# A CIN tower's lead-in: one-step scratch write, finer first pieces, 128-row dense contract, fewer gathers in front, reordered transfers

### Which function is being tuned?

```python
e = stack([tbl_f[ids[:, f]] for f in range(39)], axis=1)    # 1024 x 39 x 16
x0 = xk = e
for idx, (W, b) in enumerate([(w0, b0), (w1, b1), (w2, b2)]):   # W: 39 x fields of xk x 128
    z = relu(einsum('bhd,bkd,hks->bsd', x0, xk, W) + b[None, :, None])
    if idx != 2:
        xk = z[:, :64, :]; direct.append(z[:, 64:, :])
    else:
        direct.append(z)
h = concatenate([sum(concatenate(direct, axis=1), axis=-1), dense_ctx], axis=1)  # 256 + 16
h = maximum(h @ W_top1 + b_top1, 0); h = maximum(h @ W_top2 + b_top2, 0)
y = h @ W_top3                                               # 1024 x 1
```

### What does the change do?

Tile 0's rows and their three repeats are written to the scratch from SBUF in three DMAs, where a store and then a DMA from DRAM to DRAM did it. Tile 0's right side comes in four pieces (1, 2, 2 and 2 chunks) in place of two, with quad 0's copies between them, and VectorE's first product is cut alike. The dense operands keep their 16 rows of data but stand in buffers of 128 rows that are set to zero first, and the contract runs over all 128. ScalarE copies the left of tile 0 before it takes the first dense banks. 24 gathers in place of 30 are made before the first period. On the SyncE queue the quads of the next tile stand between the store, repeat, sides and copies of the tile after it, and the top weights are loaded after period 1's copies. Waits are recounted to fit.

```diff
-PAIR_PIECES = (0, 4)
 PIECES = [(0, 4), (4, SPREAD)]
+FIRST_PIECES = [(0, 1), (1, 3), (3, 5), (5, SPREAD)]
...
-AHEAD = 3
+FIRST_GATHERS = 24
...
-        dense_sb = hidden1[0:DENSE, :, :].rearrange("p m n -> p (m n)")
-        top1_dense_sb = hidden2[0:DENSE, :, :].rearrange("p m n -> p (m n)")
+        dense_sb = hidden1[:, :, :].rearrange("p m n -> p (m n)")
+        top1_dense_sb = hidden2[:, :, :].rearrange("p m n -> p (m n)")
...
+        def pieces(k):
+            return FIRST_PIECES if k == 0 else PIECES
+
+        def pieces_done(k):
+            return len(FIRST_PIECES) + len(PIECES) * (k - 1) if k > 0 else 0
...
+        def store_first(queue):
+
+            queue.wait_ge(s_gathered[0], 16 * GATHERS)
+            whole, rest = divmod(FIELDS * SAMPLES, GATHERS)
+            piece, turn = GATHERS * DIM, FIELDS * COLS
+            rows = gathered[:, 0, :, :].rearrange("p g d -> p (g d)")
+            flat = rows_of(0, 0, SCRATCH_ROWS)
+            queue.dma_start(bass.AP(flat.tensor, flat.offset, [[piece, whole], [turn, REPEATS], [1, piece]]),
+                            rows[0:whole, :].unsqueeze(1).broadcast_to([whole, REPEATS, piece])).then_inc(s_first_rows, 16)
+            queue.dma_start(bass.AP(flat.tensor, flat.offset + whole * piece, [[piece, 1], [turn, REPEATS], [1, rest * DIM]]),
+                            rows[whole:whole + 1, 0:rest * DIM].unsqueeze(1).broadcast_to([1, REPEATS, rest * DIM])).then_inc(s_first_rows, 16)
+            queue.dma_start(bass.AP(flat.tensor, flat.offset + REPEATS * turn, [[piece, GATHER], [1, piece]]), rows).then_inc(s_first_rows, 16)
...
+        def copy_quads(queue, k, first, end, a, done):
+
+            half = COPIES // 2
+            mine = x0c[k, first:end, half * a:half * (a + 1), :]
+            start = rows_of(k, field_of(first, a, 0), SCRATCH_ROWS)
+            if first == 0:
+                rows = bass.AP(start.tensor, start.offset, [[0, half], [COLS if a == 0 else TURNED_STEP * COLS, QUAD], [1, COLS]])
+                queue.dma_start(mine[0].rearrange("n (r c) -> n r c", r=QUAD), rows).then_inc(done, 16)
+            else:
+                rows = bass.AP(start.tensor, start.offset, [[0, half], [2 * QUAD * COLS, end - first], [1, QUAD * COLS]])
+                queue.dma_start(mine.rearrange("q n c -> n q c"), rows).then_inc(done, 16)
+
+        def copy_first(queue, first, end, done):
+            for a in range(2):
+                copy_quads(queue, 0, first, end, a, done)
+
+        def copy(queue, k):
+            for a in range(2):
+                copy_quads(queue, k, 0, 1, a, s_copied[k % 4])
+                copy_quads(queue, k, 1, QUADS, a, s_copied[k % 4])
...
         def first_sides(queue):
 
-            queue.wait_ge(s_repeated[0], 16)
+            queue.wait_ge(s_first_rows, 3 * 16)
             load_left(queue, 0, s_first_left)
-            for n, (a, b) in enumerate(PIECES):
+            for n, (a, b) in enumerate(FIRST_PIECES):
+                if n == 2:
+                    copy_first(queue, 0, 1, s_first_copied)
                 load_right(queue, 0, a, b, s_first_right[n])
+            copy_first(queue, 1, QUADS, s_first_rest)
...
-                if q == 0:
-                    sp.wait_ge(s_copied[k % 4], 4 * 16 * (k // 4 + 1))
+                if k == 0 and q < 2:
+                    sp.wait_ge((s_first_copied, s_first_rest)[q], 2 * 16)
+                elif k > 0 and q == 0:
+                    sp.wait_ge(s_copied[k % 4], 4 * 16 * ((k + 3) // 4))
...
-            sp.dma_start(dense_sb, dense).then_inc(s_dense, 16)
-            sp.dma_start(top1_dense_sb, w_top1[2 * SIZE:, :]).then_inc(s_dense, 16)
...
-            store(sp, 0)
-            repeat(sp, 0)
+            sp.wait_ge(s_cleared, 2)
+            sp.dma_start(dense_sb[0:DENSE, :], dense).then_inc(s_dense, 16)
+            sp.dma_start(top1_dense_sb[0:DENSE, :], w_top1[2 * SIZE:, :]).then_inc(s_dense, 16)
+            store_first(sp)
             first_sides(sp)
-            copy(0)
             sp.wait_ge(s_w0_ready, 1)
+            spread(0, 0)
             store(sp, 1)
-            for q in range(QUADS):
+            spread(0, 1)
+            repeat(sp, 1)
+            for q in range(2, QUADS):
                 spread(0, q)
-            repeat(sp, 1)
             sides(sp, 1)
-            copy(1)
-            sp.dma_start(top1_sb[0:HALF, 0, :], w_top1[HALF:SIZE, :]).then_inc(s_top, 16)
-            sp.dma_start(top1_sb[HALF:SIZE, 0, :], w_top1[0:HALF, :]).then_inc(s_top, 16)
-            sp.dma_start(top1_sb[:, 1, :], w_top1[SIZE:2 * SIZE, :]).then_inc(s_top, 16)
-            sp.dma_start(top2_sb[:, :, :], w_top2.rearrange("(m p) n -> p m n", p=128)).then_inc(s_top, 16)
+            copy(sp, 1)
             for k in range(TILES):
+                spread(k + 1, 0)
                 if k + 2 < TILES:
                     store(sp, k + 2)
+                spread(k + 1, 1)
+                if k + 2 < TILES:
                     repeat(sp, k + 2)
+                spread(k + 1, 2)
+                if k + 2 < TILES:
                     sides(sp, k + 2)
-                    copy(k + 2)
-                for q in range(QUADS):
-                    spread(k + 1, q)
+                spread(k + 1, 3)
+                spread(k + 1, 4)
+                if k + 2 < TILES:
+                    copy(sp, k + 2)
+                if k == 1:
+                    sp.dma_start(top1_sb[0:HALF, 0, :], w_top1[HALF:SIZE, :]).then_inc(s_top, 16)
+                    sp.dma_start(top1_sb[HALF:SIZE, 0, :], w_top1[0:HALF, :]).then_inc(s_top, 16)
+                    sp.dma_start(top1_sb[:, 1, :], w_top1[SIZE:2 * SIZE, :]).then_inc(s_top, 16)
+                    sp.dma_start(top2_sb[:, :, :], w_top2.rearrange("(m p) n -> p m n", p=128)).then_inc(s_top, 16)
...
-            for k in range(AHEAD):
-                for g in range(GATHERS):
-                    gather(k, g)
+            done = FIRST_GATHERS
+            for n in range(FIRST_GATHERS):
+                gather(n)
             for k in range(TILES):
-                g = 0
                 for la in (1, 2):
                     for j in of_kind(la, "P"):
                         subtract(k, la, j)
                         for _ in range(GATHERS_BEHIND[la].get(j, 0)):
-                            gather(k + AHEAD, g)
-                            g += 1
+                            gather(done)
+                            done += 1
...
-            pe.wait_ge(s_repeated[0], 16)
+            pe.wait_ge(s_first_rows, 3 * 16)
             contract_dense(0, DENSE_PARTS)
...
+            nc.vector.memset(dense_sb, 0.0).then_inc(s_cleared, 1)
+            nc.vector.memset(top1_dense_sb, 0.0).then_inc(s_cleared, 1)
...
+            take_left(0)
             take_dense(0, DENSE_PARTS)
-            take_left(0)
```

More of the change, by code:

```diff
@@ L172, in build @@
         s_sides = [sem(f"sides_loaded{n}") for n in range(2)]
+        s_first_rows = sem("rows_of_first_tile_written")
+        s_first_copied = sem("copies_of_first_quad_written")
+        s_first_rest = sem("copies_of_first_tile_written")
         s_first_left = sem("left_of_first_tile_loaded")
-        s_first_right = [sem(f"right_of_first_tile_loaded{n}") for n in range(len(PAIR_PIECES))]
+        s_first_right = [sem(f"right_of_first_tile_loaded{n}") for n in range(len(FIRST_PIECES))]
+        s_cleared = sem("dense_buffers_cleared")
         s_x0 = [sem(f"x0_rows_spread{r}") for r in range(QUAD_RING)]
@@ L235, in repeat @@
         def repeat(queue, k):
-            queue.wait_ge(s_written[k % 2], 16 * (k // 2 + 1))
+            queue.wait_ge(s_written[k % 2], 16 * ((k + 1) // 2))
             piece = FIELDS * COLS // 16
@@ L251, in load_right @@
             queue.dma_start(right_sb[:, k % 2, first:end, :], windows).then_inc(done, 16)
+        def copy_quads(queue, k, first, end, a, done):
[15 more added lines that the diff above has]
+                copy_quads(queue, k, 1, QUADS, a, s_copied[k % 4])
         def first_sides(queue):
-            queue.wait_ge(s_repeated[0], 16)
+            queue.wait_ge(s_first_rows, 3 * 16)
             load_left(queue, 0, s_first_left)
-            for n, (a, b) in enumerate(PIECES):
+            for n, (a, b) in enumerate(FIRST_PIECES):
+                if n == 2:
+                    copy_first(queue, 0, 1, s_first_copied)
                 load_right(queue, 0, a, b, s_first_right[n])
+            copy_first(queue, 1, QUADS, s_first_rest)
         def sides(queue, k):
-            queue.wait_ge(s_repeated[k % 2], 16 * (k // 2 + 1))
+            queue.wait_ge(s_repeated[k % 2], 16 * ((k + 1) // 2))
             if k >= 2:
@@ L272, in _ @@
         def _(sp):
[L273 to L283, removed]
             def spread(k, q):
@@ L340, in _, with gather @@
         def _(pool):
-            def gather(k, g):
+            def gather(n_before):
+                k, g = divmod(n_before, GATHERS)
                 if k >= TILES:
@@ L346, in gather @@
                 at = GATHERS * k + g
```

(17 more changed lines are left out.)

### What did one profiled run look like?

The page is one execution under the profiler, slowest core; times in us unless marked ns, Lnnn a source line. Parts: engine busy times, 40 slices in busy tenths (PEclk is TensorE's granted clock), DMA queues, the critical chain, the costliest instruction groups (busy, mean ns, idle before and its releaser), DMA issues.

```text
span 1210.5 us, 12510 instructions
## 1 busy us (share of the span) xinstructions
PE 1169.2 (97%) x4100; PEld 770.5 (64%) x4100; DVE 1119.0 (92%) x976; ACT 688.2 (57%) x782; POOL 997.6 (82%) x612
## 2 busy tenths in 40 slices
PE   1889999999999999999999999999999999999997
PEld 0456666666667666666666666666666666666665
DVE  2589999999998999999998999999999899999975
ACT  1456555666564666565566565566555456556553
POOL 6678889989887889888897888899888698985553
PEclk9999999999999999999999999999999999999998
DMA  5888767767765767767675666676676577676220
GB/s 183 322 327 301 261 238 281 289 232 264 285 217 211 281 229 275 286 237 250 241 296 211 252 249 242 248 296 247 248 282 244 178 298 257 239 282 260 103 104 1
DMA packets 84881, 295.02 MB, mean 244 GB/s; under 512 B 12607, under 2 KB 22591, under 8 KB 59600
## 3 DMA queue, kind: packets, MB, share of 16 engines
q1 hardware_dynamic: 74576, 291.58, 63.9%
q0 software_dynamic: 10240, 2.64, 2.0%
HBM read 291.55 MB, written 52.24 MB: 284 GB/s over the span
## 4 chain that ended last, share of the span: by engine, by line
PE 94%; DVE 2%; DMA 2%; POOL 1%; issue 1%; ACT 1%; SPq 0%; DVEq 0%
PE z_ps L407 22%; PE z_ps L414 18%; PE z_ps L428 18%; PE z_ps L416 16%; PE z_ps L390 16%; PE spare_ps L458 1%; DMA x_rows<-x0c 1%; PE passing_ps L503 1%; DVE kept L550 1%; POOL gathered L349 1%; PE spare_ps L448 1%; PE spare_ps L449 1%; DVE low L560 0%; DVE passing_ps L550 0%; PE spare_ps L467 0%
## 5 line engine op out<-in xcount | busy, mean ns | idle before, releaser
L360 POOL TENSOR_TENSOR low<-kept,high 128x1024 fp32r<-128x1024 f32 x288 | 689.0, 2406 | 124.1 <-ACT high L656 89.8
L550 DVE TENSOR_TENSOR kept<-x_rows,z_ps 128x1024 f32<-128x1024 f32 x448 | 529.5, 1211 | 25.0 <-ACT z_ps L659 20.8
L656 ACT ACTIVATE high<-kept 128x1024 fp32r<-128x1024 f32 x288 | 305.2, 1060 | 238.2 <-DVE kept L550 226.3
L414 PE MATMUL z_ps<-high,w_high 128*128 128x512 f32 x960 | 387.9, 409 | 1.0 <-ACT high L656 0.8
L349 POOL DMA_INDIRECT gathered<-in_table,index_sb x320 | 308.4, 964 | 75.0 <-issue 61.9
L416 PE MATMUL z_ps<-high,w_low 128*128 128x512 f32 x896 | 351.0, 392 | 0.0
L428 PE MATMUL z_ps<-low,w_high 128*128 128x512 f32 x960 | 338.3, 445 | 0.0
L407 PE MATMUL z_ps<-kept,w_whole 128*128 128x512 f32 x640 | 303.7, 597 | 5.9 <-DVE kept L550 5.9
L560 DVE TENSOR_TENSOR low<-passing_ps,high 128x1024 fp32r<-128x1024 f32 x192 | 233.7, 1217 | 14.1 <-PE z_ps L428 14.0
L428 PEld LDWEIGHTS z_ps<-low,w_high 128*128 128x128 f32 x960 | 180.8, 188 | 90.7 <-issue 48.1
L550 DVE TENSOR_TENSOR passing_ps<-x_rows,z_ps 128x1024 f32<-128x1024 f32 x192 | 234.4, 1221 | 0.7 <-DMA x_rows<-x0c 0.6
(11 more groups left out here) (25 smaller groups left out, 164.1 us busy)
## 6 DMA issues: line engine op xcount, KB each, us to landing
x_rows<-x0c SPq DMA_DIRECT2D x160, 1024.0 KB, 5.3
right_sb<-x0t SPq DMA_DIRECT2D x31, 1792.0 KB
x0c<-x0t SPq DMA_DIRECT2D x64, 512.0 KB, 7.8
x0c<-x0t SPq DMA_DIRECT2D x64, 128.0 KB, 7.5
left_sb<-x0t SPq DMA_DIRECT2D x96, 80.0 KB
x0t<-x0t SPq DMA_DIRECT2D x32, 234.0 KB, 2.9
gathered<-in_table,index_sb POOLq DMA_INDIRECT x320, 3.3
x0t<-gathered SPq DMA_DIRECT2D x32, 80.0 KB, 2.8
```

Of the source, the lines that this page charges most:

```text
L360: nc.gpsimd.tensor_tensor(low_of(k, la, j), product_of(k, la, j), high_of(k, la, j).bitcast(f32), ALU.subtract).then_inc(s_low_gpsimd[la], 1)
L414: last = nc.tensor.matmul(z, w_high[la][:, 2 * i + n, :], moving, start=(j == 0 and n == 0), stop=False)
L550: nc.vector.tensor_tensor(product_of(k, la, j), rows, xk, ALU.mult).then_inc(s_prod[la], 1)
L656: nc.scalar.activation(high_of(k, la, j), product_of(k, la, j), ACT.Copy).then_inc(s_high[la], 1)
```

### What were the times without the change?

| | |
|---|---|
| median of 3 runs | 1214.4 us (1212.03 to 1214.7) |
| profiled execution | 1212.26 us, span 1210.5 us |
| busy | TensorE 1169.2, VectorE 1119.0, ScalarE 688.2, GpSimd 997.6 us |
| store of tile 0 issued | 19.96 us; the repeat behind it took 3.00 us |
| first dense matmul | 24.70 us |
| first layer 0 matmul | 35.59 us |
| store of tile 1, then five quads issued | 36.94 us, 37.33 us and on |
| first matmul of layer 1 | 48.34 us |
| x_rows, issue to landing, 15 to 66 us | median 10.3 us |
| DMA busy share, 60 to 96 us | 0.88 (0.70 from 96 to 600 us) |

### Faster or slower?

Change in run time: +2.7%.

| | before | after |
|---|---|---|
| median | 1213.9 us | 1246.1 us (1242.3 to 1250.3) |
| ratio | | 1.0266, 95% interval 1.025 to 1.0283 |
| span of the profiled execution | 1210.5 us | 1248.5 us |
| first dense matmul | 24.70 us | 26.41 us |
| first matmul of layer 1 | 48.34 us | 43.74 us |

In the profiled executions the changed kernel is 5 us ahead when tile 2's first product starts, and 38 us behind at the end. So some 43 us are lost in the thirty periods between, where the forecast had nothing change.

A forecast was written before the change was run, and what follows sets the result against it. It took TensorE as the bound after the start, busy 503.54 of 504 us from 96 to 600 us. Terms 1.7 + 3.7 + 3.7 + 1.8 + 3 - 2.5 = 11.4 us off 1214.4 gave 1203.0 us, range 1199.0 to 1209.0.

The forecast's parts named there:

- the change can move only the lead-in and the first two periods: Whole kernel: TensorE bounds it after its start, so gains or losses come only in the lead-in and first two periods.
- the way to the other side: Loop: with 24 gathers in front, quads or sides come 0.45 us late in 32 periods, 14 us, 1217 us; slower 0.03.
- Lead-in, the write: Lead-in, tile 0's rows: three stores from SBUF need about 3 us, dense contract starts earlier; 1.7 us saved.
- Lead-in, the first contract: Lead-in, tile 0's layer 0: follows the dense contract at about 30.1 us instead of waiting until 35.59; 3.7 us saved.
- Lead-in, the clock: Lead-in, TensorE: 128 rows bring and keep high speed; 3.7 us in two contracts, 1.8 in L407.
- Transfers in period 1: 60 to 96 us: next tile's quads go ahead of top weights, sides and copies, shortening VectorE's 4.1 us wait; 3 us saved.
- The early stall: Lead-in: quad 1 follows the second store and lands late for VectorE, which wants it at about 40 us; 2.5 us charged.

### Why was the prediction wrong?

The forecast was 1203.0 us, in a range of 1199 to 1209; the kernel took 1246.1.

**The main cause.** Two kinds of loads share the one SyncE queue. The sides are the operands of a tile's layer 0, 2 MB; in the period from 584 us they were wanted 18 us after their issue (594.82 to the product at 612.75). The quads are five loads of 1 MB of the next tile's rows, each wanted by a product of VectorE soon after its buffer comes free. In each period the new order of the loop puts the sides of the tile two ahead in front of quads 3 and 4 of the next tile. In the period from 584 us, quad 3 was issued 3.4 us late and took 10.7 us to land, with 12.6 us to do it in, and VectorE waited 1.5 us. Over the kernel it waited 47.9 us for quads, against 4.7 before. With only that pair of quads moved ahead of the sides the changed kernel took 1205.5 us (called the repaired kernel below); with only the new loop order put into the kernel before, it took 1250.2. The first shows that the order is needed for the loss, the second that it is enough. With the quads ahead of the sides but still behind the wait in which the queue lets the three repeats of the tile's rows land in DRAM, it took 1206.2, so it is the sides in front that cost, and not that wait.

**The step that failed: "the change can move only the lead-in and the first two periods".** I read a TensorE busy for 503.54 of 504 us as room in the transfers. A full bottleneck says that nothing is late now, not by how much it could be. The deadline of a quad could have been worked out: 12.6 us from the release of quad 3's buffer to its use. From 96 us on no quad of the kernel before took more than 7.5 us to land, but in its crowded start some took up to 16.0, so 2 MB more in front was not free: with the sides ahead quad 3 took 9.2 to 12.3 us. I did name late quads as the way to the other side, but by way of gathers that come late, at 0.45 us a period and a chance of 3 in 100. The loss against the repaired kernel was 40.6 us (1246.1 less 1205.5) over the 30 periods in which the loop loads sides, 1.4 us each.

**The 24 gathers.** I tied the danger to making only 24 gathers before the first period, in place of 30 (a store that waits for a gather inside its own period). With 30 in front the changed kernel took 1248.5 us: they had no part in it.

**Lead-in, the write: 1.7 us saved, I said.** Tile 0's rows were to reach the scratch in three writes from SBUF in about 3 us. It cost 1.8: the three writes took 6.4 us where store and repeat took 4.6. The old store landed in 1.6 us; of the three writes the last issue ended at 22.05 and the loads' wait for them ended at 26.30, 4.2 us later.

**Lead-in, the first contract.** Layer 0 of tile 0 was to follow the dense contract directly, at 30.1 us. It did follow it directly, but at 31.59, then stopped twice for pieces of the right side (1.22 and 0.57 us). The four layer 1 matmuls behind it ended 6.2 us earlier than before (43.74 + 1.95 against 48.34 + 3.56), where my terms for the lead-in up to there summed to 10.9 (1.7 + 3.7 + 3.7 + 1.8); they began 4.6 us earlier, where the first three terms gave 9.1.

**Lead-in, the clock: right, and worth nothing at the end.** I expected that the dense contract, run over 128 rows of which 112 are zero, brings TensorE's high speed on its way and keeps it. It did: four early dense banks in 5.33 us and not 7.17, four layer 1 matmuls in 1.95 and not 3.56. These are windows around the four layer 1 matmuls in the kernel before, in the kernel after, and in the repaired kernel with 16 rows and the old write put back. The third number from the right is the granted clock:

```profile
48.30:51.90 3.60, 3.60 (x6) 1.67 (x6) 3.60 (x4) 3.03 (x5) 1.40 (x1) 0.54 1.02 419
...
43.70:45.70 2.00, 1.95 (x4) 0.68 (x4) 1.45 (x2) 1.57 (x3) 0.00 (x0) 1.00 0.88 323
...
46.20:49.80 3.60, 3.60 (x6) 1.67 (x6) 3.31 (x3) 3.08 (x5) 1.38 (x1) 0.55 0.96 378
```

So the granted clock was near the low level (1.2 GHz) in the first and the third and at the high one (2.4 GHz) in the second; it is not 1.00 through the whole lead-in of the kernel before, as I had written. Up to 46 us the records show 1.00 in all three kernels, and there the durations have to tell. With 16 rows and the old write put back into the repaired kernel it took 1204.5 us against 1205.5, so the end did not move. The chain of the kernel after says why (start, duration, what):

```profile
31.52 6.56 DMA gathered<-in_table,index_sb
...
38.09 3.94 DMA x0t<-gathered
...
42.05 3.78 DMA x0t<-x0t
...
47.12 14.10 DMA right_sb<-x0t
61.22 0.02 issue
61.24 0.61 ACT spare_ps L695
```

The twentieth gather, tile 1's store, its repeat and its right side follow one another and let the first product for tile 1 start at 61.88 us, where it started at 62.58 before. The right side was issued 7.5 us earlier than before (47.12 against 54.64) and landed only some 0.7 us earlier, after 14.10 us: the DMA engines' busy share from 42 to 60 us was 1.00. Whatever TensorE gains in tile 0, it waits there; 4.6 us at 43.74 were 0.7 at 61.88. I had followed the path to the first layer 1 matmul only, and not to the next place where it meets the transfers.

**Transfers in period 1: the gain right and under-sized, its cause only one of several.** In the kernel before, VectorE waited 4.1 us, at 85.84, for the first of tile 1's quads, and I expected 3 us from the next tile's quads going ahead of the sides, the copies and the top weights. From the first product for tile 1 to that for tile 2 took 38.88 us before and 34.64 after, 4.2 us less. With only the new loop order in the kernel before it took 34.66 us, so the quads' going ahead is enough for that gain. With the loop's old order and 30 gathers in the changed kernel it took 35.38, so the rest of the change, which loads the top weights later and tile 1's transfers in another order, gives most of it too; which part of the rest does it was not separated. In the repaired kernel this stretch gave 5.1 us of the 6.6 by which its first product for tile 2 was ahead (94.89 against 101.46), and its profiled execution was 6.1 us shorter (1204.4 against 1210.5). The medians differ by 9.1 us (1205.5 against 1214.6 beside it); where the other 3 lie is not shown. The early stall that I charged at 2.5 us came as waits of 0.55 and 2.10 us for quads in tile 0, hidden like the rest.

The repaired kernel's 1205.5 us lies in the forecast's range, but not by the forecast's terms: those of the lead-in came to 8.4 us (1.7 + 3.7 + 3.7 + 1.8 less 2.5) and gave 1.4 at tile 1 there (61.15 against 62.58).

The Trainium skill, "DMA: Bandwidth & Descriptors", section "Queues, rings and completion order", says that on each DMA engine descriptors are consumed in ring order. By that rule the traces agree: quad 3 landed 9.2 to 12.3 us after its issue with the sides ahead of it on the queue, and from 96 us on no quad took more than 9.0 us with the sides behind.

### What carries over to other kernels?

Before an urgent load is moved behind others on one queue, work out its deadline (buffer free to first use) and compare it with lateness of issue plus landing with those bytes in front; a margin of some microseconds in every period is invisible in a fully busy bottleneck, and once it is exceeded, most periods pay. On a shared queue the order is by deadline: the large transfer that is wanted last goes last (here the sides: wanted 18 us after their issue, where quad 3, issued right behind them, had 9.2 us left). A gain in the lead-in counts only if the path to the next meeting point with the transfers is shorter too.

### What did the runs show of the hardware that was not expected?

- Padding a contract with rows of zeros made TensorE faster. Over 16 rows the eight matmuls of the first dense contract ran at the low level's pace (7.16 us), and the granted clock was 0.54 or 0.55 behind the second (the next four matmuls took 3.56 or 3.54 us). Over 128 rows, 112 of them zero, the same contract sped up on its way (5.33 us) and the granted clock behind the second was 1.00 (1.95 us). The seven chunks of layer 0 between took 9.09 us with 16-row work ahead of them and 6.70 us in the kernel after (1.02 + 1.98 + 3.70). The Trainium skill, "TensorE: Matmul & The Clock Gate", section "What's actually happening", says that "activity releases the throttle". The runs agree for 128 rows; with 16, eight back-to-back matmuls of 7.16 us in all did not do it.
- Three writes from SBUF to DRAM, two of them writing each piece three times (232.5 and 1.5 KB, beside 80 KB), took 6.4 us where a plain store and a DRAM-to-DRAM repeat behind it took 4.6 to 4.9. What in them is slow stays open.
